# Cross attentions with keys as score rows and whole fp32 probabilities

### What is the reference?

```python
# layer 0: 32 heads of 128, 4 key/value heads; keys are the context and the 128 tokens (2176)
hidden_states = jnp.concatenate([context, latents], axis=1)
q = (latents @ Wq).reshape(b, q_len, N_KV_HEADS, N_GROUPS, HEAD_DIM)
k = (hidden_states @ Wk).reshape(b, kv_len, N_KV_HEADS, HEAD_DIM)
v = (hidden_states @ Wv).reshape(b, kv_len, N_KV_HEADS, HEAD_DIM)
scores = jnp.einsum('bqhgd,bkhd->bhgqk', q, k) * scale
attn = jax.nn.softmax(scores.astype(jnp.float32), axis=-1).astype(q.dtype)
out = jnp.einsum('bhgqk,bkhd->bqhgd', attn, v)
return out.reshape(b, q_len, N_HEADS * HEAD_DIM) @ Wo
```

### What does the change do?

Four heads (a group) are now handled together, eight groups per layer, and a step is one tile of 128 keys for all four heads. Scores are computed with keys on the partitions: the key tile is the stationary operand and the queries of four heads are 512 moving columns, still in three fp32r products. ScalarE copies the scores to one of 17 SBUF slots (KEEP), VectorE keeps an elementwise maximum over the tiles (MAX). At the end of a group (the boundary) TensorE turns that maximum, VectorE reduces it and spreads it on diagonals, and TensorE makes of it a row that is the same on all partitions (TURN, NEG, ROW). For each tile of the next sweep VectorE adds the negated row to the scores in place (SUB), ScalarE takes the exponential in place (EXP), GpSimd adds the result to a running total (SUM), and TensorE multiplies it, in plain fp32 and not split, with an fp32 value tile (PV, 512 columns, one instruction). The probabilities are no longer turned. A loop step for tile i of group g also computes the scores of tile i-2 of the next group; blocks of keys and values for later heads follow in the same step, and their evictions in the next. Queries come out of their product already turned. The output product is one set of four per group, the ring has eight buffers, and the preparation of weights on GpSimd for the mixer after the first cross attention now stands behind the sums.

The core of the diff (left out: buffers, loads, bookkeeping of signals, the query, key, value and output products):

```diff
-RING = 5
-LAG = 2
...
+RING = 8
+GROUPS = 8
+SLOTS = 17
+SCORE_BANKS = 2
+OUT_BANKS, MAX_BANK, WORK_BANKS = (2, 3), 4, (5, 6, 7)
+DELAY = 2
...
+    def boundary(g, h, leftover):
+
+        more, old = h + 1 < GROUPS, g >= 0
+        o = [("QA", h + 1)] if more else []
+        o += ([("HOLD", g)] if old else []) + leftover
+        o += [("TURN", h), ("NEG", h)]
+        o += [("QB", h + 1)] if more else []
+        o += [("COLS", g), ("INV", g)] if old else []
+        o += [("ROW", h), ("SUB", h, 0)]
+        o += [("QC", h + 1), ("QCOL", h + 1)] if more else []
+        o += [("SPREAD", g), ("OUT", g)] if old else []
         return o
 
...
+    for g in range(GROUPS):
+        h = g + 1
+        ahead = h < GROUPS
+        new_keys = ahead and h % per_kv == 0
+        new_values = ahead and h % per_pair == 0
+        next_values = list(range(value_steps)) if new_values else []
+        first_values = list(range(early_values, value_steps)) if g == 0 else []
+        evictions = []
+        for i in range(tiles + DELAY):
+            k = i - DELAY
+            scored = ahead and 0 <= k < tiles
...
+                evictions += out
+            if first_values and i % 2 == 0 and first_values[0] <= i // 2 + 2:
+                fill, out = values(first_values.pop(0), -1)
+                fills += fill
+                evictions += out
+            if next_values and i >= 3 and i % 2 == 1:
+                fill, out = values(next_values.pop(0), g)
+                fills += fill
+                evictions += out
+            if g and i == 2:
+                plan += [("WO", g - 1, 2), ("WO", g - 1, 3), ("XADD",)]
+            if i == 14 and h + 1 < GROUPS and (h + 1) % per_kv == 0:
+                plan += [("WK",)]
+            if scored:
+                plan += [("S", h, k)]
+            if i < tiles:
+                plan += [("EXP", g, i)]
+            if scored:
+                plan += [("KEEP", h, k)]
+            if i + 1 < tiles:
+                plan += [("SUB", g, i + 1)]
+            if scored:
+                plan += [("MAX", h, k)]
+            if 1 <= i <= tiles:
+                plan += [("SUM", g, i - 1), ("PV", g, i - 1)]
+            if g and i == 1:
+                plan += [("WOA", g - 1, 0), ("WO", g - 1, 1)]
+            plan += waiting + fills
+        plan += evictions
+        if ahead:
+            plan += boundary(g, h, [e for k in next_values for e in both(values(k, g))])
+        else:
+            plan += [("HOLD", g), ("COLS", g), ("INV", g), ("SPREAD", g), ("OUT", g)]
+            plan += [("WOA", g, 0)] + [("WO", g, j) for j in (1, 2, 3)] + [("XADD",)]
...
                     elif kind == "S":
-                        _, p, half, c = e
-                        if c == 0:
+                        tile, u = e[2], self.unit(e)
+                        dst = bank_for(u % SCORE_BANKS, "s_max", t.at("s_max") + 1)
+                        pe.wait_ge(self.sem("k_lo"), key_done[tile // 4])
+                        if tile == 0:
                             pe.wait_ge(self.sem("q_lo"), t.at("q_lo"))
-                        pe.wait_ge(*bank_read[c])
-                        h = 2 * (p % 2) + half
-                        k = slice(self.off[c], self.off[c] + self.cuts[c])
-                        three_passes(pe, banks[:, c, 0:self.cuts[c]],
-                                     [(q_hi[:, h, :], q_lo[:, h, :], k_hi[:, k], k_lo[:, k])]
+                        k = slice(tile * P, (tile + 1) * P)
+                        three_passes(pe, dst, [(k_hi[:, k], k_lo[:, k], q_hi[:], q_lo[:])]
                                      ).then_inc(self.sem("s_full"), 1)
...
-                    elif kind == "T":
-                        _, p, k = e
-                        tiles = range(2 * k, min(2 * k + 2, self.tiles))
-                        c = max(c for c in range(self.nb) if self.off[c] < (tiles[-1] + 1) * P)
-                        bank = t_slot(kind, t)
-                        pe.wait_ge(self.sem("exps"), exp_done[p, 1, c])
-                        for n, tile in enumerate(tiles):
-                            for half in range(2):
-                                mm = pe.transpose(bank[:, (2 * n + half) * P:(2 * n + half + 1) * P],
-                                                  prob[:, 2 * (p % 2) + half, tile * P:(tile + 1) * P], ident)
-                        mm.then_inc(self.sem("t_full"), 1)
+                    elif kind == "TURN":
+                        dst = bank_for(self.work_bank(t), "m_neg", t.at("m_neg") + 1)
+                        pe.wait_ge(self.sem("s_max"), t.at("s_max"))
+                        for h in range(4):
+                            mm = pe.transpose(dst[:, h * P:(h + 1) * P], top[:, h * P:(h + 1) * P], ident)
+                        mm.then_inc(self.sem("m_turned"), 1)
+                    elif kind == "ROW":
+                        pe.wait_ge(self.sem("m_diag"), t.at("m_diag"))
+                        if t.local("ROW"):
+                            pe.wait_ge(self.sem("subs"), t.at("subs"))
+                        pe.matmul(banks[:, MAX_BANK, :], ones, flat(diag[:]), start=True, stop=True
+                                  ).then_inc(self.sem("m_row"), 1)
...
                     elif kind == "PV":
-                        _, p, k = e
-                        pe.wait_ge(self.sem("p_lo"), t.at("PV") + 1)
-                        if p == 0:
-                            pe.wait_ge(self.sem("v_lo"), v_done[k])
-                        if k == 0 and t.local("OUT"):
+                        g, tile = e[1:]
+                        u = self.unit(e)
+                        pe.wait_ge(self.sem("exps"), self.before.get("exps", 0) + u + 1)
+                        if g % self.per_pair == 0 and tile % 2 == 0:
+                            pe.wait_ge(self.sem("v_out"), value_done[tile // 2])
+                        if tile == 0 and g:
+                            pe.wait_ge(self.sem("e_inv"), t.at("e_inv"))
+                        kv = g // self.per_kv % 2
+                        pe.matmul(banks[:, OUT_BANKS[g % 2], :], values[:, tile, kv * P:(kv + 1) * P],
+                                  scores[:, u % SLOTS, :], start=(tile == 0), stop=(tile == self.tiles - 1)
+                                  ).then_inc(self.sem("pv"), 1)
+                    elif kind == "COLS":
+                        g = e[1]
+                        pe.wait_ge(self.sem("sums"), t.at("sums"))
+                        if g:
+                            pe.wait_ge(self.sem("held"), t.at("held", 1))
+                        for h in range(4):
+                            mm = pe.matmul(banks[:, OUT_BANKS[(g + 1) % 2], h:h + 1], total[:, h * P:(h + 1) * P],
+                                           ones[:, 0:1], start=True, stop=True)
+                        mm.then_inc(self.sem("e_cols"), 1)
+                    elif kind == "SPREAD":
+                        dst = bank_for(self.work_bank(t), "scaled", t.at("scaled") + 1)
+                        pe.wait_ge(self.sem("e_diag"), t.at("e_diag"))
+                        pe.matmul(dst, ones, flat(diag_sum[:]), start=True, stop=True).then_inc(self.sem("e_row"), 1)
...
-                    elif kind == "NORM":
-                        bank = t_slot(kind, t)
-                        pe.wait_ge(self.sem("diag"), t.at("diag"))
-                        pe.matmul(bank[:, 0:256], ones, diag[:].rearrange("p h n -> p (h n)"),
-                                  start=True, stop=True).then_inc(self.sem("t_full"), 1)
...
+                    elif kind == "KEEP":
+                        u = self.unit(e)
+                        act.wait_ge(self.sem("s_full"), t.at("s_full"))
+                        if u >= SLOTS:
+                            act.wait_ge(self.sem("pv"), self.before.get("pv", 0) + u - SLOTS + 1)
+                            act.wait_ge(self.sem("sums"), self.before.get("sums", 0) + u - SLOTS + 1)
+                        nc.scalar.activation(scores[:, u % SLOTS, :], banks[:, u % SCORE_BANKS, :],
+                                             ACT.Copy).then_inc(self.sem("s_kept"), 1)
                     elif kind == "EXP":
-                        _, p, half, c = e
-                        slot = 2 * (p % 2) + half
-                        o, w = self.off[c], self.cuts[c]
-                        if c == 0:
-                            act.wait_ge(self.sem("neg_max"), t.at("neg_max"))
-                        nc.scalar.activation(prob[:, slot, o:o + w], banks[:, c, 0:w], ACT.Exp,
-                                             bias=stat[:, slot, 10:11], accum_out=stat[:, slot, c:c + 1]
-                                             ).then_inc(self.sem("exps"), 1)
-                    elif kind == "T":
-                        n, w = t.local("T"), 256 * min(2, self.tiles - 2 * e[2])
-                        act.wait_ge(self.sem("t_full"), nxt)
-                        if n >= 3:
-                            act.wait_ge(self.sem("pv"), t.at("T", back=2))
```

(235 more changed lines are left out.)

317 lines of the change are left out of this document (136 added, 181 removed).

### Where does the old version spend its time?

How to read it: one execution, slowest core, us unless ns; L and a number is a source line. 1 busy time by engine, 2 the same in 40 slices (tenths; PEclk the granted TensorE clock), 3 DMA queues, 4 the chain that set the end, 5 groups by cost and what they waited for, 6 DMA issues and landing times.

```text
span 1340.8 us, 20172 instructions
## 1 busy us (share of the span) xinstructions
PE 1258.1 (94%) x7600; PEld 1042.7 (78%) x7600; DVE 733.5 (55%) x1568; ACT 667.9 (50%) x1617; POOL 130.1 (10%) x114
## 2 busy tenths in 40 slices
PE   6999999999999897899999999999999877999996
PEld 4988888978978665588889788888978677778772
DVE  5465565446556254235644464456445467778782
ACT  4355454346546244225544453345345447778771
POOL 0000000000002000000000000000000004565560
PEclk9999999999999999999999999999999979999997
DMA  7011111031031546021010310111025266888820
GB/s 238 1 33 40 55 41 56 1 95 40 1 95 62 182 134 215 14 63 40 9 48 1 103 55 1 60 43 56 1 64 191 101 202 242 300 297 294 304 77 9
DMA packets 73772, 129.41 MB, mean 97 GB/s; under 512 B 6712, under 2 KB 19771, under 8 KB 73420
## 3 DMA queue, kind: packets, MB, share of 16 engines
q1 hardware_dynamic: 73676, 128.11, 28.9%
HBM read 127.77 MB, written 0.33 MB: 96 GB/s over the span
## 4 chain that ended last, share of the span: by engine, by line
PE 83%; DVE 7%; ACT 5%; issue 3%; DMA 1%; SPq 0%; POOL 0%; POOLq 0%; DVEq 0%; ACTq 0%
PE banks L479 15%; PE banks L480 14%; PE banks L481 14%; PE banks L690 8%; PE banks L1462 4%; PE banks L637 4%; PE banks L722 4%; PE banks L1522 3%; ACT prob L786 2%; PE banks L985 2%; PE banks L1502 2%; PE banks L1487 1%; PE banks L1488 1%; PE banks L715 1%; PE banks L1492 1%
## 5 line engine op out<-in xcount | busy, mean ns | idle before, releaser
L807 DVE TENSOR_TENSOR pt_lo<-banks,pt_hi 128x512 fp32r<-128x512 f32 (+1 forms) x272 | 182.4, 671 | 159.9 <-ACT pt_hi L794 159.8
L794 ACT ACTIVATE pt_hi<-banks 128x512 fp32r<-128x512 f32 (+1 forms) x272 | 159.6, 587 | 159.7 <-PE banks L690 158.0
L786 ACT ACTIVATE prob<-banks,stat 128x448 f32<-128x448 f32 (+1 forms) x288 | 185.4, 653 | 13.0 <-DVE stat L874 13.0
L868 DVE TENSOR_REDUCE stat<-banks 128x1 f32<-128x448 f32 (+1 forms) x288 | 175.7, 639 | 11.9 <-PE banks L481 11.8
L690 PE MATMUL banks<-const,prob 128*128 128x128 f32 x1056 | 160.8, 274 | 20.5 <-ACT prob L786 16.9
L479 PE MATMUL banks<-pt_hi,v_hi 128*128 128x256 f32 x528 | 174.1, 330 | 2.6 <-DVE heads L902 2.6
L690 PEld LDWEIGHTS banks<-const,prob 128*128 128x128 f32 x1056 | 128.2, 141 | 51.1 <-issue 26.2
L480 PE MATMUL banks<-pt_lo,v_hi 128*128 128x256 f32 x528 | 148.8, 282 | 0.0
L481 PE MATMUL banks<-pt_hi,v_lo 128*128 128x256 f32 x528 | 148.8, 282 | 0.0
L479 PE MATMUL banks<-k_hi,q_hi 128*128 128x448 f32 (+1 forms) x288 | 116.1, 403 | 2.5 <-ACT prob L786 2.5
L479 PE MATMUL banks<-wv_hi,ctx_hi 128*128 128x256 f32 x392 | 111.1, 283 | 2.2 <-DVE wv_lo L807 1.7
(11 more groups left out here) (268 smaller groups left out, 2356.1 us busy)
## 6 DMA issues: line engine op xcount, KB each, us to landing
s_w<-s_in SPq DMA_DIRECT2D x36, 1024.0 KB, 5.5
ring<-Wq SPq DMA_DIRECT2D x64, 256.0 KB, 3.4
ring<-Wo SPq DMA_DIRECT2D x64, 256.0 KB, 3.0
s_w<-s_out SPq DMA_DIRECT2D x16, 1024.0 KB, 5.5
m_wo<-m_wo SPq DMA_DIRECT2D x32, 256.0 KB, 3.0
s_acum<-acum_rows SPq DMA_DIRECT2D x16, 512.0 KB, 6.1
e_w<-e_w SPq DMA_DIRECT2D x6, 1024.0 KB, 9.6
prob<-ctxT SPq DMA_DIRECT2D x4, 896.0 KB, 10.1
```

The lines of the kernel that those rows point to most:

```text
L786: nc.scalar.activation(prob[:, slot, o:o + w], banks[:, c, 0:w], ACT.Exp, bias=stat[:, slot, 10:11], accum_out=stat[:, slot, c:c + 1]).the ...
L794: nc.scalar.activation(pt_hi[:, n % 3, 0:w], bank[:, 0:w], ACT.Copy).then_inc(self.sem("p_hi"), 1)
L807: return nc.vector.tensor_tensor(out, in0, hi.bitcast(F32), ALU.subtract)
L868: nc.vector.tensor_reduce(stat[:, slot, 5 + c:6 + c], banks[:, c, 0:self.cuts[c]], AX.X, ALU.max).then_inc(self.sem("max_step"), 1)
```

### How fast was the old version?

| what | before |
|---|---|
| time, median of 3 (lowest to highest) | 1343.52 us (1342.74 to 1346.37) |
| profiled execution, time | 1342.59 us |
| profiled execution, span | 1340.8 us |
| TensorE matmul busy | 1258.1 us (94%) |
| VectorE busy | 733.5 us (55%) |
| ScalarE busy | 667.9 us (50%) |
| GpSimd busy | 130.1 us (10%) |
| granted TensorE clock, mean | 0.982 of full speed |

### What was expected?

TensorE was taken to bound both cross attentions. Net TensorE work of -44 us, plus 50 us of new bubbles, less 35 us of old idle time given back, made about -29 us: 1315 us, range 1265 to 1370 us.

### Did it help?

Run time went up by 0.78%.

The changed kernel takes 1354.09 us (median of 4, 1353.68 to 1355.22), the kernel before, measured beside it, 1343.13 us (median of 4): a ratio of 1.0078 (95% interval 1.006 to 1.0096), slower. The profiled execution took 1354.44 us, its span is 1352.6 us.

A forecast was written before the change was run, and what follows sets the result against it.

The forecast's parts named there:

- the first scores of each layer: At each layer's start, scores chained through two banks were to leave TensorE new bubbles of 15 us.
- the last group of each layer: With no scores beside it, it was to run at GpSimd's 1.49 us, not 0.89: 20 us of new bubbles.
- boundaries: At the 16 group boundaries, new TensorE bubbles estimated at 15 us, apart from about 22 us of added work.
- 35 us of old ones: Old kernel's idle time to be given back: bare last pairs plus 22 us idle in cross-attention stretches, together about 35 us.
- three engines nearly even: Step without key or value blocks: TensorE 1.58 us, two VectorE passes of 0.69 us, GpSimd about 1.49 us; TensorE leads narrowly.
- the old kernel's last pairs: They ran bare through turn and split; with the 22 us idle, about 35 us was to be given back.
- -44: Net TensorE work in both cross attentions: 66 us removed over 264 tiles, about 22 us back at 16 boundaries.
- The strongest way to slower: GpSimd and VectorE slow each other: bare step 2.0 us, not 1.6, +70 us, about 1384 us; slower by over 0.3%: 0.28.

### Why was the prediction wrong?

**The outcome.** The forecast was 1315 us, faster by some 28 us; measured were 1354.1 us, slower by 11 us: within the stated range of 1265 to 1370 us, but on the other side of the kernel before. The main cause is the place of the key evictions in the queues. ScalarE and VectorE take up the eviction of a fresh key block only behind the score copy and the maximum of the following step, and TensorE waited 20 times, 24.7 us in all, for the block's low part. With those evictions moved ahead of the step's scores, and nothing else, the kernel took 1330.8 us, 1.0% faster than before. The 23.3 us of this one order are twice the 11 us by which the change lost. (The slow end of each layer, 19.2 us, is more than 11 us too, but it was in the forecast's sum; this order was not.)

**The step that failed.** The sum counted TensorE's new bubbles as "the first scores of each layer", "the last group of each layer" and "boundaries", 50 us, and gave back 35 us of old ones, 15 us more idle time in all; TensorE's idle time rose by 43.4 us. The sum held no term for the steps that carry key blocks: of the steps in the loop it priced only those without such blocks, where it saw three engines nearly even. The waits of 24.7 us are in the steps that it left out. It looked at how much work each engine has in a step, and not at the order in which the in-order queues reach the piece that TensorE needs next. The diff shows that order: evictions are appended at the end of the next step, and the step after it needs them.

**The second thing missing** was the split of the context rows in the first layer's start, which stands behind the value evictions and ahead of the maximum. The forecast had 15 us for the starts of both layers, for scores chained through two banks; TensorE's idle time in them rose from 12.8 to 32.9 us. With the split moved ahead of the key block the kernel took 1344.9 us, 9.2 us less. These two, 32.5 us, are most of the 39 us by which the forecast was off. The rest was not isolated. Part of it lies in the 35 us that the forecast gave back for idle stretches of the old kernel. Of those, 22 us were read from the trace, in the loops of both layers (345 and 460 us long); the kernel after idles 36.7 us in the same stretches, and 12 us without the waits for key blocks, so without them about 10 of the 22 us would have come back. The other 13 us, for the old kernel's last pairs, no row showed.

**The last groups** were in the sum, with about the right size: 20 us forecast for GpSimd's pace; 19.2 us came back when the sums of the last group were left out but for two tiles. That the sizes agree is luck, because the reason was half the story. GpSimd was quicker than forecast (an addition every 1.40 us, not 1.49), and waiting for it is, by subtraction, about 11 of the 19.2 us. The rest, 8.2 us, is the clock: TensorE idled 7.4 us before the first layer's column sums, and behind them (450 to 454 us) the granted clock was 0.50, the lower of its two levels (1.2 GHz). That column product, the spread and the output product took 1.88, 2.06 and 5.24 us, which are 0.80, 1.11 and 3.69 us at a granted clock of 1.00 with the sums left out. The page "TensorE: Matmul & The Clock Gate" of the Trainium skill (section "What's actually happening") says that the throttled clock is the default and activity releases it; this trace agrees, with 0.50 there and 0.99 to 1.00 in the loops.

**What was right.** The value product in plain fp32 costs 0.86 us a tile for four heads (forecast 0.89). A step without key or value blocks takes 1.55 us (forecast 1.58), with TensorE narrowly ahead. The boundaries between groups run almost without gaps (TensorE's waits for the turned maximum and for its row are 5.4 us in the whole run): there the forecast of 15 us was too high. Their work was forecast as 22 us for 16 of them; the four new pieces (0.44, 0.79, 0.97 and 0.86 us) make 49 us, of which an estimated 22 us (48 pieces of 0.45 us) stand in for the old kernel's turns of queries and rows of sums. TensorE's busy time fell 31.6 us where the sum had -44; the products at half speed in the two tails are 8.2 us of the difference. With all three losses taken out at once (the sums of the last group still missing) the kernel took 1302.1 us, 42 us below the kernel before, so the saving was there. The two edits that keep the result were not run together without the third; their savings give an estimate of 1321.6 us.

**The strongest way to slower** that was named, GpSimd and VectorE slowing each other, did not happen: VectorE's subtraction and maximum took 0.68 and 0.69 us beside 319.5 us of GpSimd additions, as a like pass took 0.69 us without them. Both read one operand from a PSUM bank. The page "SBUF — State Buffer" of the Trainium skill (section "SBUF: two separate sides") says that the two engines contend where VectorE reads two SBUF inputs and GpSimd reads SBUF too. The trace agrees: one such VectorE operation of 512 elements, in the mixer, took 0.69 us with GpSimd idle (at 1127 us) and 1.63 us beside a GpSimd operation (at 1138 us). The mean of 16 of them, 1.34 us (1.33 before the change), on which the forecast rested, told of two SBUF operands and not of the new passes.

### What carries over to other kernels?

When work is dealt out to in-order queues, follow each produced block to its first reader and count what stands ahead of it in every queue on the way; an eviction placed one step's copy and maximum too late cost 1.2 us each time, though in the step looked at ScalarE and VectorE had each idled 3 us just before. Price the start and the end of a pipelined loop by themselves: there the partner work that hides the slowest engine is missing, and the clock may fall as well. A change that saves engine time and is slower all the same may have kept its saving: take the new waits out one at a time before it is put down as a failure.

### What did the runs show of the hardware that was not expected?

A GpSimd addition of 128x512 fp32 on two SBUF operands took 1.26 to 1.47 us (median 1.28), and a dependent chain of them one every 1.40 us; the GpSimd group read before, with an fp32r result, had 1.49 us. After 7.4 us without work TensorE's next products ran at about half speed (1.88 us where 0.79 us is usual, at a granted clock of 0.50), and in the second layer the output product at the end of that row of small stages still took 6.25 us and not 3.43, at a granted clock of 0.65 (1076 to 1084 us). One VectorE operation on two SBUF operands of 512 elements took 0.69 us with GpSimd idle and 1.63 us beside a GpSimd operation.
